# Adding the two halves of a layer's sums: one VectorE tensor_reduce on PSUM in place of a ScalarE copy and a VectorE add

**Profile.** One profiled execution on the slowest core, in us unless ns is written; L12 is line 12 of the kernel. 1 busy time (PEld: TensorE's weight loads), 2 busy tenths in 40 slices (PEclk: granted clock), 3 DMA queues, 4 the chain that ended last, 5 costly groups with the idle time before them and its releaser, 6 DMA issues.

```text
span 2857.4 us, 64055 instructions
## 1 busy us (share of the span) xinstructions
PE 2796.0 (98%) x19048; PEld 2780.5 (97%) x19048; DVE 2728.0 (95%) x2516; ACT 1896.1 (66%) x5570; POOL 493.6 (17%) x457
## 2 busy tenths in 40 slices
PE   3999999999999999999999999999999999999998
PEld 3999999999999999999999999999999999999996
DVE  5999999999999999999999999999999999999993
ACT  3666666666667666667666666666666666666663
POOL 5876676666100000000000000000000000000000
PEclk8999999999999999999999999999999999999998
DMA  6333333333322322323323223323323323223310
GB/s 189 87 76 82 85 77 80 85 76 81 79 67 70 76 66 71 77 67 70 77 66 72 76 66 71 76 65 71 76 66 70 77 66 71 76 66 71 76 44 1
DMA packets 233707, 211.64 MB, mean 74 GB/s; under 512 B 35516, under 2 KB 230804, under 8 KB 233423
## 3 DMA queue, kind: packets, MB, share of 16 engines
q1 hardware_dynamic: 218409, 199.09, 28.6%
q0 software_dynamic: 13760, 7.81, 1.5%
q10 hardware_dynamic: 1362, 3.17, 0.4%
HBM read 140.47 MB, written 3.93 MB: 51 GB/s over the span
## 4 chain that ended last, share of the span: by engine, by line
PE 94%; DVE 2%; SPq 1%; DMA 1%; issue 1%; ACT 0%; DVEq 0%; ACTq 0%
PE ps L638 56%; PE ps L645 34%; PE ps L657 3%; DVE xl L419 1%; DVE x L412 1%; PE ps L689 1%; SPq L318 1%; DMA x<-in_w0a 0%; SPq L311 0%; PE ps L697 0%; SPq L226 0%; DMA hr<-hr 0%; DMA yraw<-in_w 0%; DVE yraw L426 0%; DMA e_near_far<-scratch_e 0%
## 5 line engine op out<-in xcount | busy, mean ns | idle before, releaser
L638 PE MATMUL ps<-w,xh 125*128 125x400 f32 (+1 forms) x9088 | 1880.9, 348 | 44.1 <-ACT xh L497 38.5
L497 ACT ACTIVATE xh<-x 125x1024 fp32r<-125x1024 f32 (+2 forms) x1152 | 1207.9, 1049 | 721.7 <-PE ps L645 556.0
L638 PEld LDWEIGHTS ps<-w,xh 125*128 125x128 f32 (+1 forms) x9088 | 1585.7, 190 | 45.5 <-issue 38.8
L419 DVE TENSOR_TENSOR xl<-x,xh 125x1024 fp32r<-125x1024 f32 (+2 forms) x1152 | 1390.6, 1207 | 67.5 <-PE ps L645 38.5
L412 DVE TENSOR_TENSOR x<-hr,e_rep 125x1024 f32<-125x1024 f32 x1024 | 1247.8, 1219 | 12.6 <-DMA hr<-hr 12.6
L645 PEld LDWEIGHTS ps<-w,xl 125*128 125x128 f32 (+1 forms) x9088 | 1192.7, 192 | 12.8 <-DVE xl L419 12.8
L645 PE MATMUL ps<-w,xl 125*128 125x200 f32 (+1 forms) x9088 | 1188.3, 273 | 11.8 <-DVE xl L419 11.8
L534 ACT ACTIVATE ps<-ps,bias_sb 100x32 f32<-100x32 f32 x2032 | 506.1, 249 | 0.0
L534 ACT ACTIVATION_READ_ACCUMULATOR ps<-ps,bias_sb (+1 forms) x2032 | 401.1, 197 | 0.0
L257 POOL DMA_INDIRECT rows<-in_table,idx x160 | 268.0, 1675 | 67.7 <-issue 42.5
L514 ACT ACTIVATE yraw<-ps 128x400 f32<-128x400 f32 x192 | 97.1, 506 | 179.6 <-PE ps L645 179.6
(11 more groups left out here) (40 smaller groups left out, 69.2 us busy)
## 6 DMA issues: line engine op xcount, KB each, us to landing
e_rep<-scratch_e SPq DMA_DIRECT2D x512, 120.0 KB
e_near_far<-scratch_e SPq DMA_DIRECT2D x501, 120.0 KB
hr<-hr SPq DMA_DIRECT2D x512, 80.0 KB
hr<-hr SPq DMA_DIRECT2D x512, 45.0 KB
e_rep<-scratch_e SPq DMA_DIRECT2D x512, 5.0 KB
scratch_e<-rows POOLq DMA_DIRECT2D x217, 16.0 KB, 2.2
rows<-in_table,idx POOLq DMA_INDIRECT x160, 6.9
e_rep<-in_w SPq DMA_DIRECT2D x4, 400.0 KB, 6.0
```

What stands on the lines that cost most here:

```text
L419: nc.vector.tensor_tensor(xl[0:s.k, s.at % LBUF, 0:s.tiles, :], x[0:s.k, s.at % XBUF, 0:s.tiles, :], xh[0:s.k, s.at % HBUF, 0:s.tiles, :]. ...
L497: nc.scalar.activation(xh[0:s.k, s.at % HBUF, 0:s.tiles, :], x[0:s.k, s.at % XBUF, 0:s.tiles, :], ACT.Copy).then_inc(xh_ready, 1)
L638: nc.tensor.matmul(ps[:, acc_bank(s.layer, c), 0:2 * MAPS], xh[0:s.k, buf_h, a, c * P:(c + 1) * P], w[s.layer][0:s.k, t, :, :].rearrange(" ...
```

**Timings so far.**

| | before |
|---|---|
| median of 3 runs | 2857.7 us |
| profiled execution, its own time | 2859.03 us |
| its span in the profile | 2857.4 us |
| TensorE matmul (PE) busy | 2796.0 us (98%) |
| VectorE (DVE) busy | 2728.0 us (95%) |
| ScalarE (ACT) busy | 1896.1 us (66%) |
| ScalarE copy of one half, L514 | 192 times, 506 ns each |
| VectorE add of the halves, L426 | 192 times, 568 ns each |
| chain that ended last, by engine | PE 94%, DVE 2%, others 1% or less each |

**Computes.**

```python
for i, (W, bias) in enumerate(params):            # 3 layers, W is [200, fields * 40]
    x = jnp.einsum('bhd,bmd->bhmd', h, inputs).reshape(B, -1, D)
    y = jax.nn.relu(jnp.einsum('oi,bid->bod', W, x) + bias[None, :, None])
    if i != n_layers - 1:
        h, direct = jnp.split(y, 2, axis=1)       # 100 rows go on, 100 are summed over d
    else:
        direct = y
    outs.append(direct)
...
z = concatenate(outs, axis=1).sum(-1)             # then relu(z W1 + b1), relu(. W2 + b2), . W3
```

**Modification.** ScalarE's `take_half`, which copied the second 200 columns of each group from PSUM into `yraw`, goes, with its semaphore `y_half`. VectorE's `add_halves` takes over the two waits that `take_half` had, and reads both halves from PSUM itself: a `tensor_reduce` over a view whose innermost axis has the two halves, 200 elements apart. It stands at the same place in VectorE's order.

```diff
             def add_halves(s):
 
                 b = acc_bank(s.layer, 0)
-                dve.wait_ge(y_half[s.layer], s.unit + 1)
-                nc.vector.tensor_tensor(yraw[:, s.layer, :, :], ps[:, b:b + GROUPS, 0:MAPS], yraw[:, s.layer, :, :], ALU.add)\
+                dve.wait_ge(x_used, s.n + 1)
+                if not isinstance(s.unit, int) or s.unit:
+                    dve.wait_ge(y_turned[s.layer], s.unit)
+                nc.vector.tensor_reduce(yraw[:, s.layer, :, :], ps[:, b:b + GROUPS, 0:2 * MAPS].rearrange("p c (h n) -> p c n h", h=2),
+                                        mybir.AxisListType.X, ALU.add)\
                   .then_inc(y_summed[s.layer], 1)
...
-            def take_half(s):
-                b = acc_bank(s.layer, 0)
-                act.wait_ge(x_used, s.n + 1)
-                if not isinstance(s.unit, int) or s.unit:
-                    act.wait_ge(y_turned[s.layer], s.unit)
-                nc.scalar.activation(yraw[:, s.layer, :, :], ps[:, b:b + GROUPS, MAPS:2 * MAPS], ACT.Copy).then_inc(y_half[s.layer], 1)
-
...
-                    if o == 3 and s.at != N0 - 1:
-                        take_half(s)
```

More of the change, by code:

```diff
@@ L196, in build_tower @@
         x_used = sem("x_used")
-        y_half = [sem(f"y_half{l}") for l in range(3)]
         y_summed = [sem(f"y_summed{l}") for l in range(3)]
@@ L576, in _ @@
                 w1_high_part(c)
-            take_half(HEAD[N0 - 1])
             hidden(HEAD[N0 - 1])
@@ L618, in _ @@
                     output(0, 0, EARLY)
-            take_half(TAIL[-1])
             for part in range(2):
```

**Forecast.** TensorE bounds the kernel before at 42.86 us per unit; VectorE becomes the bound at 43.04. The excess of 0.18 us, 11 us over 64 units, plus 2 us at layer ends, gave 2871 us, 8 in 10 between 2859 and 2894.

**After the run.** The kernel needs nearly the same time, 0.37% more.

The changed kernel takes 2868.19 us (median of 7 runs, 2866.15 to 2869.02) against 2857.7 us before (7 runs, 2855.71 to 2861.61). The ratio is 1.0037 with a 95% interval of 1.0026 to 1.0047: slower by 10.5 us, 0.4%. The profiled execution took 2868.31 us, with a span of 2866.7 us.

What follows compares the result with a forecast made beforehand.

Steps and rivals of the forecast that it cites:

- The cost of the reduce: VectorE's sum of the halves: 0.98 us for 800 input elements, 0.41 us over the add, 1.24 us per unit.
- VectorE's sum: VectorE's time per unit in steady state: at least 41.8 us before, 43.04 us with the 1.24 us added.
- TensorE's pace: Steady state: TensorE bounds the kernel before and a unit takes 42.86 us, leaving VectorE 1.07 us of room.
- too many units: Whole run: VectorE's excess of 0.18 us per unit was counted over 64 units, 11 us.
- 2 us for layer ends: At layer ends where VectorE loses its lead, TensorE also waits for the sums or xl; 2 us added.
- ScalarE's missing copy: Removing ScalarE's copy gives nothing in steady state; the missing hop saves well under 1 us at first and last unit.
- The strongest way to the other side: Reduce takes 0.90 us or less, VectorE stays just under TensorE's pace: 2857 us, no change; within 0.2% had chance 0.25.

Runs made afterwards that it cites:

- pads added to the old kernel: Three VectorE multiplies of 344 elements per unit, their results unused, added in the loop of the kernel before; 2895.26 us, ratio 1.0131.

**Why the prediction was right.**

**The main cause.** The change made the kernel slower by 10.5 us because the work that it put on VectorE carried that engine's time per unit (8 of the 512 samples through all three layers) across TensorE's: VectorE's instructions went from about 41.8 us to 43.04 us per unit, TensorE needs 42.93 us, and so VectorE became the bound. Shown by a kernel with the reduce in two of the three layers, where VectorE stays below TensorE: a unit took 42.92 us and the kernel 2859.4 us, ratio to before 1.0006 (0.9997 to 1.0015). Shown from the other side by the changed kernel with half of two of a unit's 18 subtractions left out: all reduces in place, a unit back at 42.92 us, 2861.6 us in all. So the reduce has no price of its own in the steady part. GpSimd, which works longer in the changed kernel, is not the cause either: with the reduce in two layers it was busy for 414 of the 500 us after 500 us, and TensorE kept its pace.

**The cost of the reduce was right.** The forecast worked it out from a fixed part of 153 ns and 800 input elements at 0.96 per ns as 0.98 us, 0.41 us more than the add; it measured 0.986 us, and from its start to the next one's 0.91 instead of 0.48 us. By the Trainium skill, "VectorE: DVE Perf Modes", section "The perf-mode tier table", a tensor_reduce has the 1x form only, whatever the operand. The trace agrees, since the rate and the fixed part read from the add and from a smaller reduce give its 0.986 us.

**VectorE's sum was right.** The forecast added up the distances between starts, 34 full multiplies and subtractions of 1.135 us, two short ones of 0.88 us and three adds of 0.48 us, and then three times the extra: 43.04 us per unit. The first reduce of a unit returns after 43.04 us.

**The step that was mis-sized is TensorE's pace.** A unit was put at 42.86 us, from 455 VectorE instructions in 500 us. One instruction more or less in that window shifts the result by 0.09 us, half of the 0.18 us that it was used for. Read from one transpose to the same one a unit later, it is 42.93 us. So the excess was 0.11 us per unit and not 0.18.

**The loss was also counted for too many units, and the ends were put at nothing.** The forecast took 11 us from 64 units. In the traces the steady part cost 5.6 us: VectorE starts with a lead, and at 395 us into the run the kernel was no further behind than at 309 us. But the kernel was 1.4 us behind by then, and 2.3 us came after 2713 us. In this last stretch TensorE waits longer for a remainder and for a sum; before:

```profile
2789.22 2.03 PE L645 MATMUL ps<-w,xl 125*128 125x200 f32 x8 [2.40 <-DVE xl L419]
2823.18 3.04 PE L638 MATMUL ps<-w,xh 125*128 125x400 f32 x8 [5.62 <-DVE yraw L426]
```

and after:

```profile
2799.21 2.03 PE L636 MATMUL ps<-w,xl 125*128 125x200 f32 x8 [5.30 <-DVE xl L418]
2832.73 3.04 PE L629 MATMUL ps<-w,xh 125*128 125x400 f32 x8 [6.04 <-DVE yraw L427]
```

The first wait stands behind a load of the hidden layer, for which VectorE's multiply waits 8.05 us, against 7.15 us before. With the reduce in two layers and with fewer subtractions it was 2.82 and 2.83 us, so most of its growth came where VectorE was the bound. The forecast also had 2 us for layer ends at which TensorE waits for sums or remainders; in the steady part no such loss shows, since a unit takes exactly VectorE's sum. The forecast of 2871 us came out 3 us from the measured time because errors cancelled in part: too much for the steady part, nothing for the ends. That is luck in the number and not in the mechanism.

That the first 1.4 us are of the change is not shown. The first matmul started at 31.90 us instead of 29.75, behind embedding rows that landed later; with pads added to the old kernel, which changes nothing up to there, it started at 31.50 us. At the mark of 309 us the kernels with the reduce in two layers, with fewer subtractions and with pads in the old kernel were behind too, by 2.29, 1.58 and 0.97 us, and the first of them took no longer in all that could be measured.

**ScalarE's missing copy was right.** The forecast gave it well under 1 us, at the first and the last unit only. From the last matmul of the first layer end to its transposes it was 1.21 us with copy and add (35.47 + 0.81 to 37.49) and 1.08 us with the reduce (37.25 + 0.82 to 39.15): 0.13 us gained where the copy is on the path. In the steady part ScalarE lost 16 us of work in 500, and the kernel did not get faster.

**The strongest way to the other side** was that VectorE stays just under TensorE's pace, for which the reduce had to take 0.90 us or less. It took 0.986 us. With the reduce in two of three layers VectorE did stay under, and the time was that of before.

**What to carry to other kernels.**

Before merging two instructions into one on an engine that is nearly full, sum that engine's time per period from the distances between starts where nothing waits, and compare it with the period of the engine that sets the pace, read from one instruction to the same one a period later: here VectorE had 1.14 us to spare per unit, two thirds of the added 1.24 us cost nothing measurable, and the last third made the kernel slower. ScalarE, busy for 66% of the span, gave nothing back in the steady part when it was relieved. And where an engine loses its last idle time, look at what lived in the gaps, since a queue that has lived on a lead may show no loss until the lead is gone.

**What was not expected of the hardware.**

With VectorE full, GpSimd's gathers (indirect DMA issues that fetch the embedding rows) took seven times as long. Before (count | busy, mean ns | idle before):

```profile
L257 POOL DMA_INDIRECT rows<-in_table,idx x160 | 268.0, 1675 | 67.7 <-issue 42.5
```

and after:

```profile
L256 POOL DMA_INDIRECT rows<-in_table,idx x160 | 1886.5, 11791 | 67.7 <-issue 42.5
```

Their address adds went from 2534 to 7543 ns, while GpSimd's direct DMA issues stayed at 0.57 us. The timeline of GpSimd, after:

```profile
1495.63 18.57 POOL L256 DMA_INDIRECT rows<-in_table,idx  x1 [0.80 <-POOL idx L249]
1514.51 5.08 POOL L256 DMA_INDIRECT rows<-in_table,idx  x1 [0.30 <-issue]
1519.90 18.74 POOL L256 DMA_INDIRECT rows<-in_table,idx  x1 [0.30 <-issue]
1538.94 18.23 POOL L256 DMA_INDIRECT rows<-in_table,idx  x1 [0.30 <-issue]
```

They end at 1514.20, 1519.59, 1538.64 and 1557.17 us, and the reduces of the same stretch end at 1514.20, 1519.65, 1538.71 and 1557.25 us: in this stretch each gather ends with a reduce, the one VectorE instruction of the loop that does not read two operands from SBUF. So it is in the whole run: of the 123 gathers that began after 400 us and lasted over 3 us, all ended within 0.1 us of a reduce's end. The longer gathers go with VectorE's lost idle time and not with the reduce. Before the change VectorE was idle for 1.4% of the steady part. With the reduce in two layers it was idle for 0.5%, and a gather took 4414 ns in the mean. With all reduces and fewer subtractions it was idle for 1.4% again, and a gather took 2565 ns. With three extra multiplies per unit in the old kernel, without any reduce, it was 11662 ns:

```profile
L260 POOL DMA_INDIRECT rows<-in_table,idx x160 | 1865.9, 11662 | 67.7 <-issue 42.5
```

That the idle gaps themselves let the gathers through was not tested by itself. The Trainium skill, "SBUF — State Buffer", section "Who interferes with whom", states that a VectorE instruction with two SBUF inputs contends with a GpSimd instruction that reads SBUF, and one with at most one SBUF input does not; the ends of the gathers at the reduces agree with it.

In the changed kernel this cost nothing that shows: VectorE waited for no embedding row between 100 and 2780 us. But GpSimd, which wrote its last block out by 730 us before, now does so at 2517 us and goes at the pace at which the blocks are used, so its lead no longer grows. With three extra VectorE multiplies per unit in the old and in the changed kernel, one gather was held for 285 and 230 us, past 19 adds and 16 reduces, until VectorE itself ran out of rows. This cost 24.4 and 27.1 us in waits of VectorE; why the gather missed those openings stays open.
